# The last group of columns in two steps of two columns, two heads a load side by side, and its convolutions half by half of the image

### Which function is being tuned?

```python
pf = _merge(pf) @ Wout_p                            # patches of 8x8, one product for each patch
...
wf = jnp.einsum('...hnv,...hvd->...hnd', nds, wv)   # 4 windows of 32x32, 8 heads of 128
wf = wf + _dwconv(wv, conv_w_w, conv_w_b, WN)
wf = _merge(wf) @ Wout_w                            # (4 windows, 1024) @ (1024, 32*32*16)
wfeat = wfeat + wf
out = wfeat.reshape(b, WN, WN, WS, WS, C).transpose(0, 5, 1, 3, 2, 4).reshape(b, C, SZ, SZ)
x = out + x
# second layer, on images of (16, 64, 64)
out = jax.nn.relu(_conv2d_same(x, w1, b1))          # 3x3, 16 to 16 channels
out = _conv2d_same(out, w2, b2) + x
```

### What was edited?

The last group of four columns becomes two steps (7 and 8, `LAST` being 8) of two columns. A load of these steps holds the two columns of two heads side by side, so that four loads, called units, make a step, and the number of loads and their bytes stay. The two heads of a pair are summed in separate rows of the bank; the transposition, a product with an identity of 128 columns, becomes for these steps a product with `fold` of 64 columns, two identities on top of each other, which adds the two. Conv1, relu, halo copies, conv2 and the final addition of the last step are made once for each half of the image's width, in banks of their own. On TensorE conv1 of group 5 moves from behind the seventh head of group 6 to behind the fourth, and step 7's conv1 and conv2 stand among and behind those of step 8. The matmul of conv1 with the fifth tap now reads 64 partitions.

```diff
 CONV2_AT, TRANSPOSE_AT, CONV1_AT = 0, 1, 6
-LAST_CONV1_AT = 3
+
+LAST = GROUPS
+LC, UNITS = GC // 2, H // 2
+LATE_CONV1_AT = 3
...
+def step_columns(i):
+    return (GC * i, GC) if i < GROUPS - 1 else (GC * (GROUPS - 1) + LC * (i - GROUPS + 1), LC)
...
 def conv1_part(i):
...
-    if i < GROUPS - 1:
-        return GC * i - 1, WS, GC, ((0, GC), (0, GC))
-    return GC * i - 1, WS, GC + 2, ((0, GC + 2), (0, GC + 1))
+    col, n = step_columns(i)
+    if i < LAST:
+        return col - 1, WS, n, ((0, n), (0, n))
+    return col - 1, WS, n + 2, ((0, n + 2), (0, n + 1))
...
-    if i < GROUPS - 1:
-        return GC * i - 2, WS, GC, ((0, GC), (0, GC))
-    return GC * i - 2, WS, GC + 4, ((0, GC + 4), (0, GC + 2))
+    col, n = step_columns(i)
+    if i < LAST:
+        return col - 2, WS, n, ((0, n), (0, n))
+    return col - 2, WS, n + 4, ((0, n + 4), (0, n + 2))
...
+        B_C1_HALF, B_C2_HALF = (3, 7), (0, 1)
...
+                last_group = (GROUPS - 1) * H
+                if n < last_group:
+                    sp.dma_start(out_ring[k][:, :], a["wout_w"][n]).then_inc(s_out_slot[k], 16)
+                    return
+                step, u = (n - last_group) // UNITS, (n - last_group) % UNITS
+                two = a["wout_w"][last_group + 2 * u:last_group + 2 * u + 2, :, step * LC * OCOLS:(step + 1) * LC * OCOLS]
+                sp.dma_start(out_ring[k].rearrange("p (e f) -> p e f", e=2), two.rearrange("e p f -> p e f")).then_inc(s_out_slot[k], 16)
...
-            for i in range(GROUPS - 2, GROUPS):
+            for i in (LAST - 2, LAST, LAST - 1):
                 store(sp, s_st[0], i)
...
+            gp.tensor_tensor(out=fold[:, :], in0=ident[:, 0:P // 2], in1=ident[:, P // 2:P], op=ALU.add)
...
+            def window_out_unit(i, u):
+
+
+                n = (GROUPS - 1) * H + (i - GROUPS + 1) * UNITS + u
+                k = n % len(out_ring)
+                pe.wait_ge(s_out_slot[k], 16 * (n // len(out_ring) + 1))
+                w = out_ring[k]
+                for j in range(2 * LC):
+                    ins = mm(banks[B_OW[i % 2]][WT * j:WT * j + WT, 0:OCOLS], wfT[:, (j // LC) * 4 + u, :],
+                             w[:, OCOLS * j:OCOLS * j + OCOLS], start=u == 0, stop=u == UNITS - 1)
+                ins.then_inc(s_used, 1)
+
...
+                    if i >= GROUPS - 1:
+                        ins = mm(banks[B_OT][0:rows, k * P:k * P + P // 2], wf_st[:, i % 2, k * P:k * P + rows], fold[:, :], start=True, stop=True)
+                        continue
                     ins = transpose(banks[B_OT][0:rows, k * P:k * P + P], wf_st[:, i % 2, k * P:k * P + rows], ident[:, :])
                 ins.then_inc(s_oT, 1)
...
             def conv1(i):
+                conv1_beside(i)
+                conv1_main(i)
+
+            def conv1_beside(i):
...
-                o = banks[B_C1][:, 0:2 * n * RB].rearrange("p (h k) -> p h k", h=2)
+
+            def conv1_main(i):
+                at = whole(conv1_part(i))
+                o = banks[B_C1][:, 0:2 * at[3] * RB].rearrange("p (h k) -> p h k", h=2)
                 for k, src, shift in taps:
-                    ins = mm(o, toep[:, 0, k, :], flat(columns(src, *at, shift)), start=k == 0, stop=k == 4)
+                    rows = slice(0, P if k < 4 else P // 2)
...
                 pe.wait_ge(s_hzv, i + 1)
                 mm(o, toep[0:96, 1, 3, :], flat(columns(halo_z, *at, 0, slice(0, 96))), start=False, stop=True).then_inc(s_c2, 1)
 
-            for i in range(GROUPS):
+            def conv1_half(h):
+
+                piece = pieces(conv1_part(LAST))[h]
+                n = piece[3]
+                pe.wait_ge(s_hyv, LAST + 1 + h)
+                pe.wait_ge(s_hza, LAST)
+                for k, src, shift in taps:
+                    for m, moving in enumerate(windows(src, piece[:4], shift)):
+                        g = 2 * h + m
+                        ins = mm(banks[B_C1X][32 * g:32 * g + 32, 0:n * 2 * BL], toep_beside[:, k, :], moving, start=k == 0, stop=k == 4)
+                ins.then_inc(s_c1x, 1)
+                for k, src, shift in taps:
+                    rows = slice(0, P if k < 4 else P // 2)
+                    ins = mm(banks[B_C1_HALF[h]][:, 0:n * RB], toep[rows, 0, k, :], flat(columns(src, *piece[:4], shift, rows)), start=k == 0, stop=k == 4)
+                ins.then_inc(s_c1, 1)
+
+            def conv2_half(h):
+
+                piece = pieces(conv2_part(LAST))[h]
+                o = banks[B_C2_HALF[h]][:, 0:piece[3] * RB]
+                pe.wait_ge(s_z, LAST + 1 + h)
+                for kw in range(3):
+                    mm(o, toep[:, 1, kw, :], flat(columns(z_sb, *piece[:4], kw - 1)), start=kw == 0, stop=False)
+                pe.wait_ge(s_hzv, LAST + 1 + h)
+                mm(o, toep[0:96, 1, 3, :], flat(columns(halo_z, *piece[:4], 0, slice(0, 96))), start=False, stop=True).then_inc(s_c2, 1)
...
                     if i > 0 and h == TRANSPOSE_AT:
                         window_out_transpose(i - 1)
-                    if i > 0 and h == (CONV1_AT if i < GROUPS - 1 else LAST_CONV1_AT):
+                    if i > 0 and h == (CONV1_AT if i < GROUPS - 2 else LATE_CONV1_AT):
...
                         conv1(i - 1)
-            window_out_transpose(GROUPS - 1)
-            conv2(GROUPS - 2)
-            conv1(GROUPS - 1)
-            conv2(GROUPS - 1)
+            conv2(LAST - 3)
+            window_out_unit(LAST - 1, 0)
+            window_out_transpose(LAST - 2)
+            window_out_unit(LAST - 1, 1)
+            window_out_unit(LAST - 1, 2)
+            conv1(LAST - 2)
+            window_out_unit(LAST - 1, 3)
+            window_out_unit(LAST, 0)
+            window_out_transpose(LAST - 1)
+            window_out_unit(LAST, 1)
+            conv2(LAST - 2)
+            window_out_unit(LAST, 2)
+            window_out_unit(LAST, 3)
+            conv1_beside(LAST - 1)
+            window_out_transpose(LAST)
+            conv1_main(LAST - 1)
+            conv1_half(0)
+            conv1_half(1)
+            conv2_half(0)
+            conv2_half(1)
+            conv2(LAST - 1)
...
+            def halo_y_above_half(h):
+
+                act.wait_ge(s_y, LAST + 1 + h)
+                at = step_columns(LAST)
+                af(own(halves(halo_y, *at, 0, slice(0, 32)), 1)[:, h], own(halves(y_sb, *at, 0, slice(96, P)), 0)[:, h], ACT.Copy).then_inc(s_hya, 1)
...
+            def relu_half(h):
+
+                col, stride, wins, n, h0, _ = pieces(conv1_part(LAST))[h]
+                act.wait_ge(s_c1x, LAST + 1 + h)
+                relu_beside((col, stride, wins, n, h0, 0)).then_inc(s_hza, 1)
+                act.wait_ge(s_c1, LAST + 1 + h)
+                af(flat(columns(z_sb, col, stride, wins, n)), banks[B_C1_HALF[h]][:, 0:n * RB], ACT.Relu, bias=conv_const(0)).then_inc(s_z, 1)
...
+                if i == LAST - 1:
+                    copy_out(LAST)
+                    halo_y_above_half(0)
                 relu(i)
+            halo_y_above_half(1)
+            for h in range(2):
+                relu_half(h)
...
+            def last_half(h):
+
+                at = step_columns(LAST)
+                dve.wait_ge(s_oT, LAST + 1)
+                add_half(LAST, h).then_inc(s_y, 1)
+                dve.wait_ge(s_y, LAST + 1 + h)
+                done(v.tensor_copy(own(halves(halo_y, *at, 0, slice(32, 64)), 0)[:, h], own(halves(y_sb, *at, 0, slice(0, 32)), 1)[:, h]))
+                dve.wait_ge(s_hya, LAST + 1 + h)
+                flat_half = "p w r -> p (w r)"
+                v.tensor_copy(halves(halo_y, *at, -1, slice(64, P))[:, h].rearrange(flat_half),
+                              halves(halo_y, *at, 0, slice(0, 64))[:, h].rearrange(flat_half)).then_inc(s_hyv, 1)
+
...
+            def finish_half(h):
+
+                dve.wait_ge(s_c2, LAST - 1 + h)
+                piece = pieces(conv2_part(LAST))[h]
+                yv = flat(columns(y_sb, *piece[:4]))
+                v.scalar_tensor_tensor(out=yv, in0=banks[B_C2_HALF[h]][:, 0:piece[3] * RB].unsqueeze(1), scalar=conv_const(1), in1=yv,
+                                       op0=ALU.add, op1=ALU.add).then_inc(s_fin, 1)
...
-                if i == GROUPS - 1:
-                    finish(i - 1)
-                halo_z_shift(i)
-                if 0 < i and i != GROUPS - 2:
-                    finish(i)
+                if i < LAST - 1:
+                    halo_z_shift(i)
+                if 0 < i < LAST - 2:
+                    finish(i, i)
+            finish(LAST - 2, LAST - 2)
+            for h in range(2):
+                last_half(h)
+            halo_z_shift(LAST - 1)
+            for h in range(2):
+                dve.wait_ge(s_hza, LAST + 1 + h)
+                shift_halo_z(pieces(conv1_part(LAST))[h][:4], s_hzv)
+            for h in range(2):
+                finish_half(h)
+            finish(LAST - 1, LAST + 1)
```

More of the change, by code:

```diff
@@ L231, in build @@
         win_out = sb("win_out", [P], BF16)
+        fold = sb("fold", [P // 2])
         eps = sb("eps", [1])
```

(94 more changed lines are left out.)

### What does the profiler show before the change?

One profiled execution on the slowest core, in us unless ns is written; L12 is line 12 of the kernel. 1 busy time (PEld: TensorE's weight loads), 2 busy tenths in 40 slices (PEclk: granted clock), 3 DMA queues, 4 the chain that ended last, 5 costly groups with the idle time before them and its releaser, 6 DMA issues.

```text
span 442.0 us, 8036 instructions; the slowest of 8 cores (437.4 to 442.0 us)
## 1 busy us (share of the span) xinstructions
PE 377.4 (85%) x3282; PEld 269.8 (61%) x3282; DVE 225.8 (51%) x501; ACT 147.3 (33%) x418; POOL 44.2 (10%) x84
## 2 busy tenths in 40 slices
PE   3986995999899959989969979939769969959976
PEld 3973773686677737756657659537735835826542
DVE  1589945618649148075363381974264072272221
ACT  1269541216143132132321331424254332342222
POOL 7430000000000000000000000700320020023000
PEclk9798996899999988999969998959899988998999
DMA  7999999999999999999999999999999999999901
GB/s 227 331 347 317 315 323 341 340 320 317 341 336 329 315 338 333 341 308 341 334 335 315 337 333 334 303 334 339 327 339 339 322 339 334 342 330 325 311 25 34
DMA packets 35637, 138.07 MB, mean 312 GB/s; under 512 B 4032, under 2 KB 4720, under 8 KB 35088
## 3 DMA queue, kind: packets, MB, share of 16 engines
q1 hardware_dynamic: 35264, 136.85, 93.7%
q0 software_dynamic: 272, 0.69, 0.4%
q10 hardware_dynamic: 64, 0.02, 0.0%
HBM read 136.49 MB, written 1.05 MB: 311 GB/s over the span
## 4 chain that ended last, share of the span: by engine, by line
PE 45%; DMA 30%; DVE 19%; ACT 3%; issue 2%; SPq 0%; DVEq 0%; ACTq 0%
DMA ring<-in_w_k 21%; PE pb L698 15%; DMA out_ring<-in_wout_w 7%; PE pb L893 7%; DVE acc L1344 5%; PE pb L760 4%; PE pb L935 3%; PE pb L905 2%; DVE y_sb L1441 2%; PE pb L658 2%; PE pb L946 2%; PE pb L772 2%; PE pb L751 2%; DVE out_p_lo L1368 2%; DMA x_sb<-in_x 1%
## 5 line engine op out<-in xcount | busy, mean ns | idle before, releaser
L760 PE MATMUL pb<-ring,xs 128*32 128x256 f32 x1024 | 68.1, 400 | 0.0
L1344 DVE SCALAR_TENSOR_TENSOR acc<-vT,consts,acc 128x528 f32<-128x528 f32 (+1 forms) x64 | 56.6, 884 | 1.7
L698 PE MATMUL pb<-fl_hi,w_hi 128*128 128x512 f32 (+1 forms) x176 | 45.0, 401 | 3.9 <-DVE o_sb L1361 2.6
L760 PEld LDWEIGHTS pb<-ring,xs 128*32 128x32 f32 x1024 | 29.7, 113 | 23.6 <-issue 8.6
L905 PE MATMUL pb<-out_ring,wfT 128*32 128x320 f32 x512 | 40.5, 441 | 3.3 <-DMA out_ring<-in_wout_w 3.3
L1332 DVE TENSOR_REDUCE st<-pb 80x4 f32<-80x512 f32 x8 | 5.5, 687 | 73.5 <-PE pb L731 73.5
L698 PE MATMUL pb<-fl_hi,ring_lo 128*128 128x512 f32 (+1 forms) x192 | 43.0, 367 | 0.0
L698 PEld LDWEIGHTS pb<-fl_hi,w_hi 128*128 128x128 f32 x176 | 32.2, 204 | 17.5 <-issue 7.4
L1294 DVE TENSOR_TENSOR ring_lo<-ring,w_hi 128x1024 fp32r<-128x1024 f32 x22 | 26.7, 1222 | 28.3 <-ACT w_hi L1006 28.3
L698 PE MATMUL pb<-fl_lo,w_hi 128*128 128x512 f32 (+1 forms) x176 | 39.1, 364 | 0.0
L698 PEld LDWEIGHTS pb<-fl_hi,ring_lo 128*128 128x128 f32 x192 | 34.6, 193 | 5.1
(11 more groups left out here) (206 smaller groups left out, 559.5 us busy)
## 6 DMA issues: line engine op xcount, KB each, us to landing
ring<-in_wv_w SPq DMA_DIRECT2D x128, 512.0 KB, 18.5
out_ring<-in_wout_w SPq DMA_DIRECT2D x64, 640.0 KB, 17.9
ring<-in_wqk_w SPq DMA_DIRECT2D x16, 512.0 KB, 18.6
ring<-in_w_k SPq DMA_DIRECT2D x8, 512.0 KB, 18.0
ring<-in_w_q SPq DMA_DIRECT2D x8, 512.0 KB, 17.1
ring<-in_w_v SPq DMA_DIRECT2D x8, 512.0 KB, 17.4
out_p<-in_wout_p SPq DMA_DIRECT2D x4, 1024.0 KB, 14.3
x_sb<-in_x SPq DMA_DIRECT2D x4, 512.0 KB, 7.8
```

Of the source, the lines that this page charges most:

```text
L698: ins = mm(o, w[:, f * D:f * D + D], t[:, f, :].rearrange("p (g t) -> p g t", t=GT)[:, :, tok], start=k == 0 and f == 0, stop=k == 2 and f ...
L760: ins = mm(banks[B_WV][WT * j:WT * j + WT, 0:256], xs[:, q % (2 * PER_HEAD), :], w[:, 256 * j:256 * j + 256], start=q == 0, stop=q == WVW - 1)
L1344: done(v.scalar_tensor_tensor(out=fo, in0=fi, scalar=consts[:, DWP + t:DWP + t + 1], in1=fo, op0=ALU.mult, op1=ALU.add))
```

### What were the times without the change?

| | before |
|---|---|
| time, median of three runs | 444.39 us |
| time of the profiled execution | 443.75 us |
| its span, slowest core (core 4) | 442.0 us |
| spans of the eight cores | 437.4 to 442.0 us |
| TensorE matmul busy | 377.4 us, 85% |
| VectorE, ScalarE busy | 225.8 us (51%), 147.3 us (33%) |
| bytes moved, mean rate | 138.07 MB, 312 GB/s |
| TensorE, 410.0 to 426.0 us | 13.46 us busy, granted clock 1.00 |
| TensorE, 430.0 to 434.4 and 435.1 to 439.0 us | 4.34 and 3.70 us busy, granted clock 1.00 |

### What happened to the run time?

New time over old: 1.0074, so slower.

The changed kernel takes 447.08 us (median of 8 runs, 446.46 to 460.9) against 444.6 us (8 runs, 443.35 to 445.63): the ratio is 1.0074, with a 95% interval of 1.0048 to 1.0101. Some executions of either kernel, the one of 460.9 us and most of those on the chips of the experiments, have a die at a lower granted clock and take longer, and the ratio leaves them out. The changed kernel is slower by 0.7% (by the medians, which leave nothing out, 0.6%); the forecast was 442.0 us, and its range ended at 444.7.

The account below looks back on a forecast made before the run. The last weight load and the dependent chain behind it were taken to set the end: last unit at 428.4 us plus a tail of 8.9 gives 437.3, 2.4 less than 439.7. Predicted 442.0 us, range 439.8 to 444.7.

Parts of the forecast that it names:

- The last unit ends 1.8 us later.: Before the tail: TensorE reaches its last work later, so the last unit ends at 428.4 us instead of 426.6.
- The wait of 1.0 us in front of conv1 of group 5: In group 6: conv1, moved after head 3, finds TensorE there at 408.2 us but its halo ready at 409.2, +1.0.
- another transpose: Ahead of the last unit's end: one more transpose stands after conv1's wait, beside five units, not four, and conv2(6).
- The tail is 8.9 us.: From the last unit's end to the last addition: halving the last step shrinks the tail to 8.9 us from 13.1.
- these relus: Tail: ScalarE's step 7 relus, about 0.3 us each, precede the second half's halo and make TensorE wait 0.7 us.
- conv1 of the halves: Tail: conv1 takes 1.4 us for the first half of the last step and 1.2 us for the second.
- That the halves pay: Last step: working in halves of the image was counted within the tail's fall from 13.1 to 8.9 us.
- The other side: TensorE loses more before the last load, half-length packets land 1 to 2 us later, ScalarE's relus serialize the tail: 446.7 us.

### Why was the prediction wrong?

The forecast was 2.4 us less: the last unit 1.8 us later than the last head before, behind it a tail of 8.9 us in place of 13.1. Measured was 3.3 us more (0.74% of 444.6 by the ratio, interval 2.1 to 4.5; 2.5 by the medians). The last addition of the slowest core was forecast for 437.3 us and ended at 442.38, 5.1 later: 2.9 of that in the tail, 0.9 between group 5 and the tail, 1.3 ahead of group 5.

**The main cause: TensorE was given more to do, and more waits, in a stretch where it was already the engine that decides.** From the transposes of group 5 to the last addition a core of the changed kernel takes 34.69 us on all eight cores; before it was 31.35 where no load was waited for and 32.71 in the mean. The change puts 4.7 us of work and waits ahead of the end of the last unit and takes 1.3 us off the tail (11.78 in place of 13.11), and the waits for loads that were to hide the work were 1.4 us in the mean. With three things taken back (the fifth tap of conv1 over 128 partitions again, conv2 of group 6 behind the last unit, conv1 of group 5 behind the seventh head) and two steps, paired heads and halves kept, the same stretch took 32.10 us in the mean of four cores at full clock. The three cost 2.6 us, more than the 2.0 by which the stretch had become longer. What is kept still saves TensorE nothing: the one of these cores that waits for no load takes 31.55 us, against 31.35 before.

Step by step:

- *"The last unit ends 1.8 us later."* The direction was right, the size was not: 22.91 us from group 5 to its end, against 20.17 on the slowest core before (+2.7) and 19.60 in the mean (+3.3). The wait of 1.0 us in front of conv1 of group 5 was forecast and came exactly so (1.03). Left out was that conv1 itself became 0.2 us longer with its fifth tap over 64 partitions, twice in this stretch, and that the product with `fold` takes 0.82 us for its three pieces of 64 columns where a transposition of 128 took 0.48: it is an ordinary fp32 matmul, six records in place of three. Forecast had been "another transpose". The two make up 0.7 of the 0.9 us that were missed on the slowest core.
- *"The tail is 8.9 us."* This is the step that failed most, and with it the forecast: the tail took 11.78 us, 2.9 more, since TensorE itself is busy or waiting for ScalarE where the forecast had it wait for the halo alone, and since the halved convolutions cost more than their share of the columns:

| piece of the tail | forecast | measured |
|---|---|---|
| last unit's end to conv1 of the first half | 2.2 | 3.85 |
| conv1 of the first half | 1.4 | 2.18 |
| wait for ScalarE, conv1 of the second half | 0.7 + 1.2 | 2.00, no wait |
| conv2 in three pieces | 3.0 | 3.40 |
| last addition | 0.35 | 0.35 |

- *The first row of it.* The halo of the first half was there at 433.1 us; TensorE was not. It did conv1 of step 7 until 433.5 and then waited 0.96 us for ScalarE, since conv1 of step 8 writes the bank that the relus of step 7 read. The forecast had seen these relus, but in front of the second half. The ScalarE and VectorE timeline of the changed kernel's core 0:

```profile
432.61 0.23 ACT L1274 ACTIVATE halo_y<-y_sb 32x32 f32<-32x32 f32 x1 [1.44 <-DVE halo_y L1569]
432.86 0.26 ACT L1284 ACTIVATE halo_z<-pb,consts 16x16 f32<-16x16 f32 x1
432.94 0.19 DVE L1605 COPY halo_y<-halo_y 64x64 f32<-64x64 f32 x1 [0.16 <-ACT halo_y L1274]
433.03 0.25 ACT L1285 ACTIVATE halo_z<-pb,consts 32x16 f32<-32x16 f32 x1
433.29 0.28 ACT L1287 ACTIVATE halo_z<-pb,consts 32x32 f32<-32x32 f32 x1
433.59 0.27 ACT L1284 ACTIVATE halo_z<-pb,consts 16x16 f32<-16x16 f32 x1
433.76 0.25 ACT L1285 ACTIVATE halo_z<-pb,consts 32x16 f32<-32x16 f32 x1
434.02 0.28 ACT L1287 ACTIVATE halo_z<-pb,consts 32x32 f32<-32x32 f32 x1
```

  An activation of 16 columns takes 0.25 us, one of 96 had taken 0.33: six small ones in a row are 1.45 us, and the last of them releases TensorE at 434.45. They also start late. Their inputs were there at 431.0, but the change puts the halo copy of step 8 (L1274) in front of them on ScalarE, which waits 1.44 us for VectorE's additions before it. So this order is part of the 0.96 us; no run has them in the other order.
- *conv1 of the halves.* It was scaled with the columns, and no piece of it shrank so far. Before, the main matmuls took 3.44 us for ten records of 384 columns, so by proportion 1.15 and 0.86 were due for 128 and 96; measured were 1.50 and 1.45, and still 1.31 and 1.19 with the fifth tap over 128 partitions. The small matmuls beside them run in column groups of 32: 40 records of 64 columns in four groups took 0.70 us (conv1 of group 5), the 20 of the first half in two groups 0.68. Half the work took the same time with half of the groups side by side; no run varies the number of groups alone. The Trainium skill, "TensorEngine Tiling (Array Packing)", section "Instruction Overhead", says that a matmul with one column lasts as long as one with 60. The trace shows the like, more weakly, at greater width: 96 columns took 3% less than 128, and 9% less with the fifth tap over 128 partitions, for fp32 with a weight load for each record.
- *That the halves pay* was right: with the last step whole the tail took 12.58 us in place of 11.78 where the clock stayed up, and 14.22 on the four of eight cores where it fell behind TensorE's wait.
- *The other side*, 446.7 us, comes near the measured time, but for the most part by other terms, so that this is luck. TensorE did lose more ahead of the last unit, though not for the reasons named: ScalarE's copy of step 7 was not behind a relu (it starts 0.23 us after that relu's end), and VectorE's halo was late by the 1.0 us for each conv1 that the forecast had counted. The serial relus in the tail came. Landings later by 1 to 2 us with packets of half the length did not: with the three things taken back the last load was there 19.24 to 19.65 us after group 5 on the cores that waited for it, in the kernel before 17.95 to 20.13.

Two parts of the difference lie ahead of group 5, in the mean of the eight cores. Between the first transposes of the stage and those of group 5 the changed kernel takes 0.7 us more. So the change acts well ahead of the last 45 us: five of its conv1 lie there, with the fifth tap over 64 partitions. From the first to the second transposes, with the first conv1 between them, it took 12.83 us in the mean in place of 12.21, which is 0.6 of the 0.7. The kernel before with the tap alone changed has 12.86 there, and the changed kernel with the tap back 12.20, so this part is the tap's; the last section shows where it arises. The other 1.3 us stand before any line that the change touches on TensorE. The first transposes came at 320.4 us in the mean of the eight cores before and at 321.7 after, but at 321.8 in the kernel before with the tap alone changed, and at 320.3 in the changed kernel with its last step whole. So executions differ by as much without the change, and nothing shows that it is the cause.

That the kernel is about as fast as before with the three taken back is shown for the stretch from group 5 on, not for the whole time: it took 453.72 us against 452.18, with half of its cores at a lower clock, and the ratio lies between 1.006 and 1.036.

### What carries over to other kernels?

Moving work from behind the last transfer to ahead of it is free only as far as the engine waits there: add up its waits on each core (here 0 to 2.6 us) and compare them with the work that is moved (here conv2, 1.9 us, another transposition, 0.8, and one more unit, 0.6). When a matmul is cut along its columns, price each piece from a record of that width and with as many column groups side by side, not by proportion, and look for every bank that two steps share: its reader's small instructions are on the path, and so is whatever stands in front of them on their engine. And an edit that seems to cost nothing, as contracting over 64 partitions because the rest is zeros, can cost in every group.

### What did the runs show of the hardware?

**A change of the contracted partitions costs a gap.** The weight loads of the changed kernel, 422 to 425 us, by shape (count, busy us, mean ns, idle before):

```profile
L977 PEld LDWEIGHTS pb<-halo_y,toep 128*128 128x128 f32 x2 | 0.4, 190 | 0.1
L977 PEld LDWEIGHTS pb<-halo_y,toep 64*128 64x128 f32 x2 | 0.3, 184 | 0.3 <-issue 0.3
```

A load of 64 rows is no shorter than one of 128 (184 and 190 ns), but 0.3 us of idle time stand before the two and their matmuls last 428 ns in place of 379. The Trainium skill, "TensorE: Matmul & The Clock Gate", section "LDWEIGHTS (loading the stationary operand)", says that the time goes by the columns and not by the contraction, and the trace agrees. Its section "The mechanism" says that a weight load is pulled ahead of running matmuls where it goes to row groups that don't conflict or to the background weight buffer. A load of 128 rows shares all its row groups with the matmul ahead of it and has hardly a gap here, so row groups alone don't explain the gap. No run here shows its reason, only its price: 0.19 us for each conv1 of 256 columns at the full clock.

**At the lower clock it can cost more than its own length.** Conv1 of group 0 runs right after TensorE waited 2.8 to 3.7 us, and from 328 to 332 us the granted clock was 0.61 in the mean on core 0 of the changed kernel and 0.62 before. The interval from the first to the second transposes was at most 12.3 us on all 24 cores of the three kernels with 128 partitions there (before, and the two with the tap taken back), and 13.5 to 13.9 us on 15 of the 40 cores of the five runs with 64. In such a stretch, 332 to 336 us of core 0, first after, then before (busy us and count of each engine, granted clock, share of the DMA, GB/s):

```profile
332.00:336.00 4.00, 4.00 (x27) 1.53 (x28) 0.00 (x0) 0.87 (x3) 0.00 (x0) 0.54 0.99 346
```

```profile
332.00:336.00 4.00, 4.00 (x55) 1.67 (x51) 1.53 (x9) 0.79 (x3) 0.00 (x0) 0.95 0.98 347
```

After, the granted clock is 0.54 in the mean, near the lower of its two levels (1.2 and 2.4 GHz), before 0.95; with the same busy 4.00 us TensorE gets 27 records done instead of 55. In part these are different records; the same 24 of three heads, first after, then before, take

```profile
332.63 3.30 PE L924 MATMUL pb<-out_ring,wfT 128*32 128x320 f32 x24
```

```profile
331.49 2.24 PE L905 MATMUL pb<-out_ring,wfT 128*32 128x320 f32 x24
```

The tap is the cause as far as counts show it: 15 cores of 40 against none of 24, and three of eight where nothing but the tap was changed. Why the lower level lasts longer on some cores and not on others these runs don't tell.
